# Zeros in the last two steps' scores marked by a one-source comparison and counted by TensorE

### What is the reference?

```python
qh = (q @ Wq.T).reshape(B, S, H, dh).transpose(0, 2, 1, 3)
kh = (k @ Wk.T).reshape(B, S, H, dh).transpose(0, 2, 1, 3)
vh = (v @ Wv.T).reshape(B, S, H, dh).transpose(0, 2, 1, 3)
scores = jnp.einsum('bhqd,bhkd->bhqk', qh, kh) / math.sqrt(dh)
scores = jnp.where(mask_pad == 0, NEG, scores)
scores = jnp.tril(scores)
scores = jnp.where(scores == 0, NEG, scores)
attw = jax.nn.softmax(scores, axis=-1)
out = jnp.einsum('bhqk,bhkd->bhqd', attw, vh)
out = out.transpose(0, 2, 1, 3).reshape(B, S, E)
out = out @ Wo.T + bo
return layer_norm(out + res, gamma, beta)
```

### Which lines change?

VectorE no longer folds the copies of the last two steps into `all_nonzero`. It overwrites each copy with its marks (1 where a score isn't zero, else 0), in one operation with one source over all 3072 columns. TensorE sums `all_nonzero` (now of the first 14 steps only) and the two marked copies: 18 matmuls into one bank instead of 6, of which 9 are put between matmuls of the last two batches and 9 stand at the end. The count is compared with three times as much. The first folding that stood behind the bias of step M-2 and the check of the denominators that stood among the work between the last two maxima leave that place; the check now stands behind the last maximum, ahead of the bias. TensorE spreads the maxima of step M-2 one part of the output projection earlier.

```diff
+            def count_ones(a, parts, first=False, final=False):
+                for k in parts:
+                    last = nc.tensor.matmul(count_ps, one_col[:, :], a[:, k * 512:(k + 1) * 512],
+                                            start=first and k == parts[0], stop=final and k == parts[-1])
+                return last
...
             y_part(A[:, 0:E], attnT, 0, 0, True)
+            spread_max(m)
             y_part(A[:, 0:E], attnT, 0, 1, False).then_inc(s_y, 1)
-            spread_max(m)
...
             pv_early(N - 2, last_O[0])
+            pe.wait_ge(s_last_aTc, 1)
+            pe.wait_ge(s_zero, M - 2)
+            count_ones(all_nonzero, (0,), first=True)
             pe.wait_ge(s_tri, 3 * M - 1)
             pv_late(N - 2, last_O[0])
+            count_ones(all_nonzero, (1,))
             pe.wait_ge(s_tri_dve, 1)
             pv_early(N - 1, last_O[1])
+            count_ones(all_nonzero, (2,))
             pe.wait_ge(s_tri, 3 * M)
             pv_late(N - 1, last_O[1])
+            count_ones(all_nonzero, (3,))
...
-            pe.wait_ge(s_last_aTc, 1)
             residual_part(last_y[0], L, 0)
             y_part(last_y[0], last_attnT, 0, 0, False)
+            count_ones(all_nonzero, (4, 5))
             pe.wait_ge(s_last_attn, 2)
             last_columns(1)
             residual_part(last_y[1], L, 1)
+            pe.wait_ge(s_last_zero, 1)
+            count_ones(s_copy[(M - 2) % 2], (0, 1, 2))
             pe.wait_ge(s_last_aTc, 2)
             y_part(last_y[0], last_attnT, 0, 1, False).then_inc(s_y, 1)
             y_part(last_y[1], last_attnT, 1, 0, False)
             y_part(last_y[1], last_attnT, 1, 1, False).then_inc(s_y, 1)
-            pe.wait_ge(s_last_zero, 4)
-            for k in range(SW // 512):
-                last = nc.tensor.matmul(count_ps, one_col[:, :], all_nonzero[:, k * 512:(k + 1) * 512],
-                                        start=(k == 0), stop=(k == SW // 512 - 1))
-            last.then_inc(s_count, 1)
+            count_ones(s_copy[(M - 2) % 2], (3, 4, 5))
+            pe.wait_ge(s_last_zero, 2)
+            count_ones(s_copy[(M - 1) % 2], range(6), final=True).then_inc(s_count, 1)
...
-            def last_nonzero(m, part):
...
-                nc.vector.tensor_tensor(all_nonzero[:, part], s_copy[m % 2][:, part], all_nonzero[:, part],
-                                        ALU.logical_and).then_inc(s_last_zero, 1)
+            def mark_nonzero(m):
                 dve.wait_ge(s_max, m + 1)
+                a = s_copy[m % 2]
+                nc.vector.tensor_scalar(a[:, :], a[:, :], 0.0, None, ALU.not_equal).then_inc(s_last_zero, 1)
...
             score_bias(m)
-            last_nonzero(m, slice(0, 1536))
             add_residual(L - 2, A)
             for i in range(T):
                 take_den(L - 1, i)
                 divide(L - 1, i)
-            check_den(L - 1)
             statistics(L - 2)
...
             m = M - 1
             score_max(m)
+            check_den(L - 1)
             score_bias(m)
-            last_nonzero(m - 1, slice(1536, SW))
+            mark_nonzero(m - 1)
             last_divide(0)
...
-            last_nonzero(m, slice(0, 2048))
+            mark_nonzero(m)
             last_divide(1)
             check_den(L)
...
-            last_nonzero(m, slice(2048, SW))
...
-            nc.vector.tensor_scalar(ok[0:1, 0:1], total[:, :], float(P * SW), None, ALU.is_ge).then_inc(s_ok, 1)
+            nc.vector.tensor_scalar(ok[0:1, 0:1], total[:, :], float(3 * P * SW), None, ALU.is_ge).then_inc(s_ok, 1)
```

More of the change, by code:

```diff
@@ L912, in score_max @@
                 dve.wait_ge(s_s, m + 1)
-                after(dve, s_zero, m - 1)
+                after(dve, s_zero, min(m - 1, M - 2))
                 after(dve, s_tr, m - 1)
```

### What did one profiled run look like?

How to read it: one execution, slowest core, us unless ns; L and a number is a source line. 1 busy time by engine, 2 the same in 40 slices (tenths; PEclk the granted TensorE clock), 3 DMA queues, 4 the chain that set the end, 5 groups by cost and what they waited for, 6 DMA issues and landing times.

```text
span 159.7 us, 3305 instructions
## 1 busy us (share of the span) xinstructions
PE 145.5 (91%) x1249; PEld 96.2 (60%) x1249; DVE 121.3 (76%) x185; ACT 92.0 (58%) x125; POOL 86.0 (54%) x131
## 2 busy tenths in 40 slices
PE   7998999999999998999999999999999988889980
PEld 7666655565666666665656566666666656456430
DVE  6248483858887779958985899677976888997992
ACT  3215756493739481786559573868288646668420
POOL 5000506250443227586748744874757577895983
PEclk9999999999999999999999999999999999999997
DMA  5698000420023000601050012301020100010013
GB/s 154 192 290 225 28 4 0 137 64 0 0 66 135 0 2 3 200 0 47 25 174 23 4 66 68 129 4 66 0 70 0 66 2 0 4 68 0 4 66 133
DMA packets 8528, 10.05 MB, mean 63 GB/s; under 512 B 696, under 2 KB 6208, under 8 KB 8512
## 3 DMA queue, kind: packets, MB, share of 16 engines
q1 hardware_dynamic: 7968, 9.58, 19.1%
q10 hardware_dynamic: 544, 0.26, 0.6%
HBM read 7.74 MB, written 2.10 MB: 62 GB/s over the span
## 4 chain that ended last, share of the span: by engine, by line
PE 68%; DVE 14%; ACT 8%; POOL 4%; issue 3%; DVEq 0%; ACTq 0%; POOLq 0%
PE m_ps L507 19%; PE m_ps L576 10%; PE m_ps L525 9%; PE s_ps L535 8%; PE m_ps L604 6%; PE m_ps L583 4%; PE s_ps L541 4%; ACT prob L824 4%; ACT o_sb L831 3%; DVE y L999 3%; DVE stats L1004 3%; PE m_ps L596 2%; PE s_ps L628 2%; DVE s_copy L915 2%; DVE attn L979 2%
## 5 line engine op out<-in xcount | busy, mean ns | idle before, releaser
L390 POOL TENSOR_SCALAR_AFFINE_SELECT prob<-prob 128x512 f32<-128x512 f32 (+1 forms) x48 | 36.6, 790 | 54.6 <-ACT prob L824 54.6
L915 DVE TENSOR_SCALAR_CACHE_REDUCE s_copy<-s_ps 128x3072 bf16<-128x3072 f32 x16 | 53.7, 3354 | 13.3 <-PE s_ps L535 13.3
L824 ACT ACTIVATE prob<-s_ps,bias 128x2048 f32<-128x2048 f32 (+1 forms) x32 | 47.6, 1538 | 5.0 <-DVE bias L921 5.0
L535 PE MATMUL s_ps<-qz,kT_b 32*128 32x256 f32 (+1 forms) x192 | 31.8, 480 | 1.1 <-DVE kT_b L1024 0.6
L926 DVE TENSOR_TENSOR all_nonzero<-s_copy,all_nonzero 128x3072 bf16<-128x3072 bf16 x14 | 24.5, 1748 | 0.0
L535 PEld LDWEIGHTS s_ps<-qz,kT_b 32*128 32x128 f32 x192 | 15.4, 183 | 12.7 <-ACT prob L824 8.2
L541 PE MATMUL s_ps<-qz,kT_b 32*128 32x256 f32 x128 | 22.5, 426 | 0.1
L576 PE MATMUL m_ps<-prob,v 128*32 128x256 f32 x240 | 19.2, 391 | 0.0
L507 PE MATMUL m_ps<-xT_b,wq 128*128 128x256 f32 x64 | 17.0, 408 | 1.9 <-ACT o_sb L831 1.2
L831 ACT COPY o_sb<-m_ps 128x256 f32<-128x256 f32 x30 | 11.2, 372 | 9.1 <-PE m_ps L583 9.1
L525 PE MATMUL m_ps<-wv,cT_b 128*128 128x256 f32 x64 | 15.9, 392 | 0.4 <-ACT o_sb L831 0.2
(11 more groups left out here) (109 smaller groups left out, 196.9 us busy)
## 6 DMA issues: line engine op xcount, KB each, us to landing
xT_b<-in_xT_dram SPq DMA_DIRECT2D x8, 256.0 KB, 3.0
cT_b<-in_cT_dram SPq DMA_DIRECT2D x8, 256.0 KB, 3.6
x_b<-in_x_dram SPq DMA_DIRECT2D x8, 256.0 KB, 2.7
out_dram<-z SPq DMA_DIRECT2D x6, 256.0 KB, 2.2
wv<-in_WvT_dram SPq DMA_DIRECT2D x1, 256.0 KB, 2.9
wo<-in_WoT_dram SPq DMA_DIRECT2D x1, 256.0 KB, 4.2
out_dram<-y SPq DMA_DIRECT2D x2, 128.0 KB, 1.7
out_dram<-z SPq DMA_DIRECT2D x2, 128.0 KB, 1.8
```

Of the source, the lines that this page charges most:

```text
L390: pool.affine_select(out=diag, in_=diag, compare_op=ALU.is_ge, fill=0.0, base=0, pattern=[[0, n] for n in free] + [[1, P]], channel_multip ...
L535: return nc.tensor.matmul(s_ps[:, EARLY_BANK[strip], at:at + (heads.stop - heads.start) * S], kT_b[p][rows, j, 0:P], qz[p][rows, j, heads, ...
L824: nc.scalar.activation(prob[m % 2][:, part], s_ps[:, :, :].rearrange("p a n -> p (a n)")[:, part], ACT.Exp, bias=bias[m % 2][:, :], scale= ...
L915: nc.vector.tensor_scalar(s_copy[m % 2][:, :], s_ps[:, :, :].rearrange("p a n -> p (a n)"), SCALE, None, ALU.mult, ALU.max, accum_out=gmax ...
```

### How fast was the old version?

| what | value |
|---|---|
| time, median of 3 runs | 160.55 us (159.67 to 160.71) |
| the profiled execution's own time | 161.16 us |
| its span in the trace | 159.7 us |
| PE busy | 145.5 us (91%) |
| DVE busy | 121.3 us (76%) |
| ACT busy | 92.0 us (58%) |
| POOL busy | 86.0 us (54%) |

### What did the forecast say?

VectorE was taken to set the pace up to the last maximum, then TensorE, the triangles' cut and the last tiles the end; -0.95 + 0.7 + 0.7 - 0.3 gave +0.15 us, so 160.6 us, 8 in 10 between 159.6 and 161.4.

### Did it help?

Slower: a run takes 1.0% more time than it did.

The changed kernel takes 162.0 us (161.38 to 162.28, 4 runs), against 160.56 us before: a ratio of 1.0103 with a 95% interval of 1.0071 to 1.0135 (the two medians alone divide to 1.009). It is slower, by about 1.4 us.

The account below looks back on a forecast made before the run.

Parts of the forecast that it names:

- Gain of 0.95 us ahead of the last maximum: VectorE before the last maximum: removing folding (1.07 us, little won) and check (0.65 us, counted whole) gains about 0.95 us.
- Three counts ahead of the last multiplication by the values, 0.25 us late: TensorE, last batches: waits of some 0.4 us take most of three added counts, leaving that multiplication about 0.25 us late.
- Output projection 0.7 us late by the counts between: TensorE: three counts plus five more ahead of the last output projection delay it 0.7 us, so 0.3 us early in all.
- Nine counts at the end instead of six, 0.7 us: TensorE's end: 9 counts follow instead of 6, another 0.7 us; the count ends some 0.35 us later than before.
- 0.3 us of slack ahead of the last store: Kernel's end: last result moves from 156.23 to 156.6 us, last store from 157.32 to about 157.5; slack takes 0.3 us.
- Whether the marking is fast does not matter: VectorE's marking: whether the comparison takes half of the folding's time or the same matters little, as TensorE is behind it.

### Why was the prediction wrong?

The forecast was 160.6 us with a range up to 161.4, no change; measured were 162.0 us against 160.56. The main cause is the twelve count matmuls added to TensorE. With everything else of the change in place and TensorE back at six counts behind everything, the kernel took 159.9 us, against 162.0 with eighteen; in the traces the last store is issued 1.71 us earlier without them. Two terms of the forecast's sum failed above all: the gain ahead of the last maximum was put at 0.95 us and 0.33 came, and the counts between other matmuls were put at 0.7 us and cost 1.13. Stages below are counted from the end of the maximum of step M-2, up to which the two kernels do the same.

- **Gain of 0.95 us ahead of the last maximum: failed, 0.33 us came.** The forecast counted the check of the denominators, which was moved behind the last maximum, with its whole 0.65 us, and 0.3 us for the residual that comes earlier without the folding ahead of it. The check's own work is short: the same operation takes 0.18 us elsewhere. Its 0.65 us ended at 138.96 us, with a GpSimd operation that ended at 138.92: most of it was a wait for GpSimd. With the check gone the wait passed on to the next small VectorE operation, the one for the variance, which grew from 0.30 to 0.65 us. In the kernel before and in the changed one alike, that operation ended with GpSimd's first addition of beta (140.25 and 140.22 us; 138.78 and 138.77 us), and the last maximum began right behind it. So GpSimd, not VectorE's list, set the start of the last maximum. A swap in GpSimd's list alone, which took its addition away from there, cut the variance operation to 0.17 us and brought the last maximum from 5.93 to 5.44 us. The Trainium skill ("SBUF — State Buffer", section "SBUF: two separate sides") says that VectorE and GpSimd share one pair of SBUF ports under an exclusive lock, for VectorE operations that use both ports or read two SBUF inputs, and that whichever starts first keeps the pair for its whole instruction while the other is blocked. The ends at 138.78 and 138.77 us, and the 0.17 us once GpSimd was idle, agree with that.

- **Where the 0.33 us came from: a term that the forecast did not have.** TensorE spreads the maxima of step M-2 one part of the projection earlier. The bias behind it started 0.56 us behind the point of reference instead of 0.88, and the exponentials, the triangles and GpSimd's addition of beta all came 0.32 to 0.33 us earlier with it. That is the whole gain, so by these rows the removed check and the removed folding won nothing there. With only the spread and the check moved, and the folding kept, the last maximum started at the same 5.93 us; no run moved the spread without the check.

- **Three counts ahead of the last multiplication by the values, 0.25 us late: right.** The first two fell into waits that were there: the multiplication behind them starts 13.97 us behind the point of reference with them and 13.96 without. With the third, ScalarE's copy of the last product and all that follows from it came 0.19 us later: from the start of those multiplications to VectorE's first reading of the rows it is 148.88 - 145.66 = 3.22 us with the counts between, 149.44 - 146.41 = 3.03 us with six at the end. The fourth fell into the wait for that copy.

- **Output projection 0.7 us late by the counts between: failed, 1.13 us.** Three counts stand ahead of the last multiplication by the values and six behind it, nine in all; the forecast counted five behind it, and let about 0.7 of their 5 x 0.23 = 1.15 us vanish in waits. The fourth did vanish. The fifth and sixth took 0.52 us and made the transposes of the last attention columns another 0.30 us later (4.50 against 4.01 us behind the same start, less the 0.19). The last three took 0.74 us and made the projection 0.64 us later again. So of the 1.26 us of these five, the waits took 0.32 and 0.94 us were paid. A wait takes a filler only up to the moment at which it would have ended; what runs over delays the matmul behind it. The next wait then gives nothing back if it is for a result of that matmul: the transposes were 0.49 us late in all, and ScalarE's copy of them came 0.49 us late too. The 0.17 us for which TensorE waited for that copy in the kernel before had another owner and were gone in the changed one. ScalarE had come to the copy late because GpSimd's root ahead of it took 1.60 us; beside the shorter marking the root took 1.34 us, and with six counts at the end the copy started 17.30 us behind the point of reference, against 17.44 with the folding kept and only the spread and the check moved.

- **Nine counts at the end instead of six, 0.7 us: right.** They took 2.10 us against 1.46. The last result stands behind their test, and with that result put ahead of it the last store came 0.58 us earlier and the kernel took 161.13 us.

- **0.3 us of slack ahead of the last store: failed in the main, 0.07 us came.** The last result came 1.30 us later and the last store 1.23. In the kernel before, the last store waited for GpSimd's last addition of beta and was issued 0.58 us behind the store ahead of it, in the changed kernel 0.37 us behind it: 0.21 us of slack. But the last result took 0.62 us instead of 0.49, as the GpSimd operation beside it ended 0.34 us behind its start and not 0.18, and that used up most of the slack.

- **Whether the marking is fast does not matter: right but for some 0.13 us.** It took 0.95 and 1.14 us over 3072 columns, where the folding took 1.21 us over 2048 and 1.05 over 1024, and VectorE then idled 1.78 us waiting for the last output projection. What its length did change is GpSimd's root beside it (1.34 instead of 1.60 us), and with it the last output projection, 17.73 us behind the point of reference with six counts at the end against 17.86 with the folding kept. The Trainium skill ("VectorE: DVE Perf Modes", section "The perf-mode tier table") gives for 2048 bf16 elements 1224 ns with two sources and 693 ns with one; the folding's 1.21 us agrees with the first, and no run here has the second over 2048.

The sum at the last store, by the runs: -0.48 us for all of the change but the twelve counts (the 0.33 us, and 0.15 more, most of it with the shorter root), +1.13 for the nine counts between and +0.58 for those at the end. That is +1.23 us, where the forecast had +0.15 and the medians say +1.4. The explanation of the 0.15 us is read from the traces and was not tested alone.

### What carries over to other kernels?

A filler, that is an extra matmul put into a wait of TensorE, is free only as far as it ends before the wait would have. What runs over is paid in full, and where the engines hand work back and forth the later waits do not give it back: here 0.94 of the 1.26 us of five fillers, though each stood at a wait. Ask as well who owns a wait before it is filled, since the same change can shorten it. VectorE idled 1.78 us at the place where TensorE, with the work moved to it, was busy for 4.20 of 4.20 us (149.0 to 153.2); work moved onto the engine that sets the end has to fit into waits measured in the changed kernel. And before the duration of a small operation is booked as a gain, see whether it ends together with an operation of another engine; if it does, the next one inherits the wait, and what helps is to start the other engine's work earlier or to put it elsewhere.

### What did the runs show of the hardware?

VectorE's variance operation, over 128x2 f32 elements in SBUF, took 0.17 us with GpSimd idle and 0.30 to 0.65 us with GpSimd at work, and each time it ended within 0.03 us of the end of GpSimd's operation. It goes the other way too: GpSimd's root over 128x2 elements takes 0.70 us elsewhere, but 1.60 beside a folding of 1.21 us and 1.34 beside a marking of 0.95, and both times it ended 0.56 us behind VectorE's operation. The reciprocals and the reads from PSUM that ran beside the same GpSimd work kept their 0.25 and 0.17 us. A count matmul of 512 bf16 columns with one column of weights added 0.23 us to TensorE in a row of nine (2.05 us in the chain), and 0.14 to 0.26 us put between f32 matmuls, although its own row reads 0.38 us: the rows overlap, so what one more matmul costs is read from the next start, not from its duration. The start of the common tail varied by 1.1 us between executions whose instructions up to there are the same, and all of that was there by the first maximum (12.56 to 13.67 us), so two spans alone would have shown 0.2 us where 1.4 was the truth.
